# A two-layer graph network on one core: five early pieces a step in place of four, and layer 1's second operands in PSUM

## The diff under test

`GROUP_PIECES` goes from 4 to 5: each step of layer 0 gathers 20 times in place of 16, the 196 pieces make 39 full steps and one piece more, and `early_rest` does only that piece. In layer 1, three operands of VectorE move from SBUF to PSUM: `b` (copied there by ScalarE once a tile), the score weights (copied once) and the gate (written there by ScalarE). VectorE waits for the copy of `b` (`s_second`) in place of the load of `own`.

```diff
@@ -53,7 +53,7 @@
 EARLY = 8
 READY = (20, 52)
 PIECE = EARLY // 2
-GROUP_PIECES = 4
+GROUP_PIECES = 5
 
 WINDOW = 32
 SROW = RUN + EARLY
@@ -117,11 +117,12 @@
     REC_PART = -(-T // 7)
     FIRST_E = READY[0] // 2
 
-    GROUPS_E = 2 * T // GROUP_PIECES
+    GROUPS_E = -(-2 * T // GROUP_PIECES)
+    LAST_E = 2 * T - (GROUPS_E - 1) * GROUP_PIECES
     GROUPS_L0 = TPAIRS - FIRST_E
-    GROUPS_1 = T // GROUP_PIECES
-    assert FULL == T - 1 and 0 < REST and GROUPS_E * GROUP_PIECES == 2 * T and GROUPS_L0 < GROUPS_E
-    assert FIRST_E % 2 == 0 and GROUPS_1 % 2 == 0 and TPAIRS % 2 == 1
+    GROUPS_1 = T // GROUP_PIECES // 2 * 2
+    assert FULL == T - 1 and 0 < REST and GROUPS_L0 == GROUPS_E - 1
+    assert FIRST_E % 2 == 0 and TPAIRS % 2 == 1
 
 
     ROW = max(r for r in range(1, T * D // (PARTS * PCOLS) + 1) if E % r == 0)
@@ -294,7 +295,6 @@
         pre = sb("pre", [P, SLOTS, H])
         act_w = sb("act_w", [P, SLOTS, H])
         z = sb("z", [P, SLOTS])
-        gate = sb("gate", [P, SLOTS])
         msg = sb("msg", [P, SLOTS, D])
         chunk_max = sb("chunk_max", [P, D])
         run_max = sb("run_max", [P, D])
@@ -339,12 +339,18 @@
 
 
 
-        ps_pairs = [psum(f"ps_pairs{h}", [P, 2 * BANK]) for h in range(2)]
+        ps_4 = psum("ps_4", [P, 4 * BANK])
+        ps_pairs = [ps_4[:, 2 * BANK * h:2 * BANK * (h + 1)] for h in range(2)]
         ps_acc = [psum(f"ps_acc{h}", [P, BANK]) for h in range(2)]
         ps_t = psum("ps_t", [P, BANK])
         ps_y = psum("ps_y", [P, BANK])
         ps_sum, ps_u, ps_h = ps_acc[0], ps_acc[1], ps_pairs[0]
         ps_idx = ps_t[:, 0:P].bitcast(BF16)
+
+
+        ps_b = ps_4[:, BANK:3 * BANK].rearrange("p (a w) -> p a w", a=2)[:, :, 0:H]
+        gate = ps_4[:, 3 * BANK:3 * BANK + SLOTS]
+        ps_we2 = ps_4[:, 4 * BANK - H:4 * BANK]
 
 
         s_passed = sem("s_passed")
@@ -450,6 +456,7 @@
         s_ew = [sem(f"s_ew{e}") for e in range(GROUP_PIECES)]
         s_el = sem("s_el")
         s_finished = sem("s_finished")
+        s_second = sem("s_second")
         s_pre = sem("s_pre")
         s_act = sem("s_act")
         s_mirror = sem("s_mirror")
@@ -641,7 +648,7 @@
 
             def early_rest(g):
 
-                for e in range(GROUP_PIECES):
+                for e in range(LAST_E):
                     pool.wait_ge(s_ew[e], 16 * g)
                     for k in range(PIECE):
                         gather(ebuf[:, e, k, :], hA_table[0:(READY[1] + 1) * P, :],
@@ -672,8 +679,7 @@
                 for c in range(2):
                     early_gather(jj, c, READY[1])
             early_gather(TPAIRS // 2, 0, READY[1])
-            for g in range(GROUPS_L0, GROUPS_E):
-                early_rest(g)
+            early_rest(GROUPS_L0)
 
 
             with pool.If(highest_degree(pool) > RUN):
@@ -810,9 +816,10 @@
                 store_early(TPAIRS - 2, e)
             wait_alone(sp, s_x1, T - 2)
             load_nodes(T - 1, 1, REST)
-            for j in range(TPAIRS - 1, FIRST_E + GROUPS_E):
-                for e in range(GROUP_PIECES):
-                    store_early(j, e)
+            for e in range(GROUP_PIECES):
+                store_early(TPAIRS - 1, e)
+            for e in range(LAST_E):
+                store_early(TPAIRS, e)
 
 
             with sp.If(highest_degree(sp) > RUN):
@@ -1391,13 +1398,13 @@
             def pre_act(rows, i):
 
                 v.tensor_tensor(pre[:, :, :], rows[:, :, D:WROW],
-                                own_at(i, 0, H).to_broadcast([P, SLOTS, H]), ALU.add).then_inc(s_pre, 1)
+                                ps_b[:, bass.ds(i & 1, 1), :].to_broadcast([P, SLOTS, H]), ALU.add).then_inc(s_pre, 1)
 
             def weigh(w):
 
                 v.wait_ge(s_pre, w + 1)
                 v.scalar_tensor_tensor(out=act_w[:, :, :], in0=pre[:, :, :], scalar=0.0,
-                                       in1=bc_mid(we2_rows[:, :], SLOTS), op0=ALU.max, op1=ALU.mult).then_inc(s_act, 1)
+                                       in1=bc_mid(ps_we2, SLOTS), op0=ALU.max, op1=ALU.mult).then_inc(s_act, 1)
 
             def score(w):
 
@@ -1429,7 +1436,8 @@
 
             def first_chunk(i, before):
 
-                wait_alone(v, s_own, i * 16 + 16)
+
+                wait_alone(v, s_second, i + 2)
                 wait_alone(v, s_el, i * 16 + 16)
                 pre_act(early_rows_of(i, 0), i)
 
@@ -1663,7 +1671,7 @@
             for c in range(2):
                 act.wait_ge(s_ownw[c], 16 * (T // 2))
             for e in range(GROUP_PIECES):
-                act.wait_ge(s_ew[e], 16 * GROUPS_E)
+                act.wait_ge(s_ew[e], 16 * (GROUPS_E - (e >= LAST_E)))
             for i in range(3):
                 if i:
                     act.wait_ge(s_own, 16 * i)
@@ -1673,6 +1681,11 @@
                         act.wait_ge(s_el, 16 * i)
                     load_early(i, i)
 
+            def copy_b(i):
+
+                act.activation(ps_b[:, bass.ds(i & 1, 1), :], own[:, bass.ds(i & 3, 1), 0:H], ACT.Copy
+                               ).then_inc(s_second, 1)
+
             def gate_of(w):
                 act.wait_ge(s_z, w + 1)
                 act.activation(gate[:, :], z[:, :], ACT.Sigmoid, bias=be2_col[:, 0:1]).then_inc(s_gate, 1)
@@ -1696,10 +1709,12 @@
                 if before_it is not None:
                     hidden(before_it)
                 gate_of(before + 2)
+                if next_it is not None:
+                    wait_alone(act, s_own, i * 16 + 32)
+                    copy_b(i + 1)
                 if own_next or early_next:
                     wait_alone(act, s_finished, i)
                 if own_next:
-                    wait_alone(act, s_own, i * 16 + 32)
                     load_own(i + 2, (i + 2) & 3)
                 if early_next:
                     wait_alone(act, s_el, i * 16 + 16)
@@ -1711,6 +1726,9 @@
                 if next_it is not None:
                     gate_of(before + n)
 
+            act.activation(ps_we2, we2_rows[:, :], ACT.Copy).then_inc(s_second, 1)
+            act.wait_ge(s_own, 16)
+            copy_b(0)
             walk = Walk(act, "walk_act")
             gate_of(0)
             gates(0, None, False, False, 1)
```

## The program it belongs to

```python
h = relu(layernorm(x))
h_neigh = segment_sum(h[src], dst) / maximum(deg, 1)
x = x + relu(h @ W_self + h_neigh @ W_neigh + b)

h = relu(layernorm(x))
xs = h[src]
e = sigmoid(relu(concat([xs, h[dst]]) @ We1 + be1) @ We2 + be2)
m = e * xs
messages = concat([segment_max(m, dst), segment_sum(m, dst)])
x = x + relu(concat([messages, h]) @ Wn1 + bn1) @ Wn2 + bn2 + h
```

## The kernel as it stood

| what | value |
|---|---|
| median of 3 runs | 7489.15 us (7454.77 to 7496.84) |
| the profiled execution | 7449.31 us, span 7447.6 us |
| TensorE busy | 3790.4 us (51%) |
| VectorE busy | 4358.9 us (59%) |
| ScalarE busy | 1821.8 us (24%) |
| GpSimd busy | 4198.7 us (56%) |
| layer 0, 700 to 2900 us | TensorE 1623, VectorE 1341, ScalarE 1305, GpSimd 1116 us busy of 2200, granted clock 0.90 |
| layer 1, 3250 to 7400 us | TensorE 2002, VectorE 2440, ScalarE 311, GpSimd 2536 us busy of 4150, granted clock 0.50 |

### Profiler output for the unedited kernel

How to read it: one execution, slowest core, us unless ns; L and a number is a source line. 1 busy time by engine, 2 the same in 40 slices (tenths; PEclk the granted TensorE clock), 3 DMA queues, 4 the chain that set the end, 5 groups by cost and what they waited for, 6 DMA issues and landing times.

```text
span 7447.6 us, 108922 instructions
## 1 busy us (share of the span) xinstructions
PE 3790.4 (51%) x24783; PEld 3339.6 (45%) x24784; DVE 4358.9 (59%) x9411; ACT 1821.8 (24%) x3642; POOL 4198.7 (56%) x3884
## 2 busy tenths in 40 slices
PE   0006767787778780144444444544444544455551
PEld 0005656777777670133434344444444444444441
DVE  5786656666666660255655565656665655665662
ACT  5105555666666660000000000000000000000000
POOL 5226334555555557666666656666666656556555
PEclk9999888999998995555555555555555555555555
DMA  7110112232222234323232323232323233233331
GB/s 215 36 23 15 31 30 75 92 93 85 92 91 85 86 96 148 102 78 84 82 85 83 85 81 88 83 85 83 91 83 90 83 87 83 83 84 94 84 86 29
DMA packets 402220, 611.88 MB, mean 82 GB/s; under 512 B 191933, under 2 KB 274979, under 8 KB 402107
## 3 DMA queue, kind: packets, MB, share of 16 engines
q0 software_dynamic: 182688, 377.75, 18.8%
q1 hardware_dynamic: 150357, 130.12, 5.4%
q10 hardware_dynamic: 69094, 103.21, 4.6%
HBM read 470.99 MB, written 118.43 MB: 79 GB/s over the span
## 4 chain that ended last, share of the span: by engine, by line
PE 28%; issue 25%; DVE 17%; another core or an unknown queue 14%; ACT 7%; DVEq 6%; POOL 1%; ACTq 1%; SPq 0%; DMA 0%; POOLq 0%
PE ps_pairs L1772 9%; PE ps_acc L1780 8%; PE ps_acc L1750 6%; ACT counts_f L1591 5%; DVE act_w L1399 5%; DVE chunk_max L1415 3%; DVE msg L1410 2%; PE ps_acc L1849 2%; DVEq L1393 1%; DVE z L1405 1%; DVEq L1410 1%; DVE pre L1393 1%; DVEq L1475 1%; ACT hot L1541 1%
## 5 line engine op out<-in xcount | busy, mean ns | idle before, releaser
L566 POOL DMA_INDIRECT counts_f<-hA_table,stage x2496 | 2592.3, 1039 | 1672.6 <-issue 756.0
L1750 PE MATMUL ps_acc<-msg,ident 128*128 128x64 f32 (+1 forms) x4974 | 1271.6, 430 | 1222.3 <-DVE msg L1410 1024.8
L1750 PEld LDWEIGHTS ps_acc<-msg,ident 128*128 128x128 f32 x4974 | 1121.1, 326 | 1372.8 <-DVE msg L1410 710.5
L1591 ACT ACTIVATE counts_f<-ps_pairs 128x784 bf16<-128x784 f32 x1568 | 1263.6, 823 | 841.0 <-PE ps_pairs L1772 592.8
L1772 PE MATMUL ps_pairs<-hot 128*128 128x196 bf16 x6272 | 862.9, 263 | 519.5 <-ACT counts_f L1591 303.1
L1780 PE MATMUL ps_acc<-pieces_f,counts_f 128*128 128x192 bf16 x9604 | 1079.5, 255 | 6.6 <-ACT counts_f L1591 4.6
L1780 PEld LDWEIGHTS ps_acc<-pieces_f,counts_f 128*128 128x128 bf16 x9604 | 933.3, 140 | 10.6 <-issue 7.9
L1393 DVE TENSOR_TENSOR pre<-counts_f,own 128x512 f32 (+1 forms) x854 | 591.9, 693 | 512.9 <-issue 266.4
L566 POOL DMA_INDIRECT extra_f<-hA_table,estage x624 | 778.1, 1247 | 193.6 <-issue 193.6
L1678 ACT ACTIVATE gate<-z,be_col 128x4 f32<-128x4 f32 x854 | 253.1, 296 | 2581.2 <-DVE z L1405 2259.8
L1772 PEld LDWEIGHTS ps_pairs<-hot 128*128 128x128 bf16 x6272 | 552.1, 102 | 654.4 <-issue 623.1
(11 more groups left out here) (239 smaller groups left out, 3278.2 us busy)
## 6 DMA issues: line engine op xcount, KB each, us to landing
early_rows<-extra_f SPq DMA_DIRECT2D x196, 384.0 KB
counts_f<-early_rows ACTq DMA_DIRECT2D x98, 768.0 KB
counts_f<-hA_table,stage POOLq DMA_INDIRECT x2496
counts_f<-counts_f SPq DMA_DIRECT2D x78, 288.0 KB
own<-own_rows ACTq DMA_DIRECT2D x98, 128.0 KB
extra_f<-hA_table,estage POOLq DMA_INDIRECT x624
hA_table<-node ACTq DMA_DIRECT2D x98, 96.0 KB
sorted_rows<-srt SPq DMA_DIRECT2D x14, 252.0 KB, 2.7
```

The costliest lines, as they stand in the source:

```text
L566: return pool.indirect_dma_start(to, None, table, bass.IndirectOffsetOnAxis(ap=idx, axis=axis))
L1591: act.activation(counts[:, c, nodes, :].rearrange("p (b h) t -> p b (h t)", h=2), ps_pairs[g & 1][:, :].rearrange("p (b w) -> p b w", b=BA ...
L1750: return pe.matmul(ps_sum[:, 0:D], ident[:, :], rows, start=False, stop=False, skip_group_check=True)
```

## Forecast, written ahead of the run

The prediction took VectorE and stalls at tile boundaries to pace layer 1, and GpSimd alone to hold the stretch between layers. It summed 7489 - 195 + 15 + 5 - 30 = 7284 us, range 7185 to 7350.

## Measured

The edit cost 5.4% of the run time.

The change made the kernel slower: 7867.69 us (median of 10 runs, 7843.65 to 7904.19) against 7477.21 us for the kernel before (ten runs), a ratio of 1.054 with a 95% interval of 1.0506 to 1.0574. The profiled execution took 7871.97 us, its span is 7870.3 us.

What follows compares the result with a forecast made beforehand.

Steps and rivals of the forecast that it cites:

- The gathers between the layers: Between the layers: 156 of the 160 early gathers, 1.25 us apart, leave a path only GpSimd holds, saving 195 us.
- the term: Layer 0: four more gathers fit each pair's idle GpSimd time, but overrunning one tile's 19.5 us loses 10 to 20 us.
- the tail: Last step of layer 0: its longer tail was to cost about 5 us.
- the step that failed: Layer 1: gathers hardly set the pace; VectorE and stalls at tile boundaries do, so only 30 us were expected from gathers.
- The 30 us forecast as a gain from undisturbed gathers: Layer 1: undisturbed gathers were to save 30 us, with no change in VectorE's own durations.
- upper bound for freed gathers: Layer 1: at most 92 ns for each of 2276 gathers, or 209 us, if VectorE's two-SBUF-operand operations hold GpSimd up.
- The way to a slower kernel: PSUM operands cost VectorE 154 us and layer 0 stretches 78 us, giving 7526 us; chance of slower by over 0.5%: 0.04.
- The rival's other part: Layer 0 stretches by 2 us in each of 39 pairs, 78 us; chance of slower by over 0.5%: 0.04.

## Afterwards

### Why the prediction was wrong

It said 7284 us, in a range of 7185 to 7350, faster with a chance of 0.93; the kernel took 7868 us, where the kernel before takes 7477.

**The main cause.** In layer 1 the new operands freed GpSimd, and freeing GpSimd was the harm. VectorE's operations on two SBUF operands used to hold gathers back (mean 1039 ns, longest 1496); with one operand in PSUM a gather takes 946 ns, at most 1012, and runs go unhindered at 1.25 us. In such runs the small register steps by which VectorE's sequencer prepares its instructions take 0.70 us in place of some 0.05, and VectorE stands still in between: 950 slow steps in place of 190, and layer 1 takes 372 us more. That it is the pace, and not PSUM, is shown: with the whole change and a pause (an idle GpSimd operation of 0.41 us after each gather) that puts gathers 1.53 us apart in layer 1, no slow steps were left, layer 1 took 4011 us in place of 4777, and the kernel 7005 us, against 7412 for the kernel before on the same chip. The Trainium skill, "SBUF — State Buffer", section "SBUF: two separate sides", names the lock that ended: a port pair which a VectorE operation with two SBUF inputs holds against GpSimd. The traces agree that gathers get shorter without it, 946 ns in place of 1039; that the lock was of use, no page says.

**The gathers between the layers: right.** 156 gathers, 195 us, were to leave the path. From layer 0's last product to layer 1's first `pre` it went from 228 to 41 us.

**Layer 0: the term was too small by twelve times.** The prediction saw that twelve gathers and a scatter overrun one tile's 19.5 us, and allowed 10 to 20 us of lost time and 5 for the tail. It was 239 us, 6.1 us in each of 39 pairs. It asked whether GpSimd has the time, and GpSimd has; it did not ask who waits behind GpSimd. Two things did. SyncE issues the next edge windows behind the store of the fifth piece, which waits for its gathers. And signals came late here too: ScalarE's waits for nothing visible went from 33 to 208 us between 1300 and 2750 us. With the pause alone layer 0's last product moved from 3029 to 2936 us, and with the pause and the window loads ahead of the last three stores it was at 2745 (on another chip); the kernel before with the pause has it at 2751, without it at 2796 to 2809. On a third chip, with the loads ahead but no pause, it was at 3196, no earlier than the 3128 and 3214 of two kernels with the old order there.

**Layer 1: the step that failed.** "So the gathers hardly set the pace; VectorE and stalls at tile boundaries do." The first half holds for data: VectorE seldom waited for rows. The second half took the stalls for a fixed price. They were the gathers' doing, and the trace of before had the evidence: VectorE waited 577.9 us for "remote" before `msg`, with GpSimd busy in some 70% of that time and TensorE in 15%, and a 45 ns step took up to 1397 ns. With the pause and the old operands all slow steps went, and the kernel before itself became 215 us faster (7196 us in one run, against 7412). The 30 us forecast as a gain from undisturbed gathers turned into a loss of 372 because those gathers feed the stalls. Once the stalls are gone, the prediction's own upper bound for freed gathers (209 us) is nearly reached: with the pause in both kernels, layer 1 takes 4011 us with the operands in PSUM and 4212 in SBUF.

**The way to a slower kernel was the wrong one.** The prediction's rival priced 60 ns more for each operation that reads PSUM. The Trainium skill, "Perfetto Trace Analysis", section "Optimizing Scalar/DVE Operations", would bear that out: about 125 ns of access overhead for VectorE on PSUM against 60 on SBUF. Here the measurement decides otherwise: with one of two operands in PSUM `pre` took 686 ns in place of 693, `msg` 416 in place of 420. The rival's other part, 2 us a pair in layer 0, named the right place with a third of the size.

**What stays open.** By what path close gathers slow VectorE's sequencer is not found, nor at which spacing between 1.33 us (1016 slow steps) and 1.53 (none) it ends. The gathers' transfers themselves do not drag: the last of a gather's 16 semaphore writes came 2.3 us after its start, on the median, at the first place of a run and at the twentieth alike. The Trainium skill, "NOTIFIC — the notification-queue block", section "Overflow: three behaviours, one of which stalls the engine", says that the block which writes an engine's trace records can push back on its producers. The traces hint at it without settling it: of the 39,936 semaphore writes of layer 1's gathers, the trace of before holds 7,808, the trace after the change 6,171, and with the pause 20,319, so far more records are missing where the gathers follow closely. All times here come from executions that were recorded (each has its span and granted clock), so no run tells whether the slow steps, and with them the loss, would be there without the records; this was not tried.

### What to carry to other kernels

An engine that is freed runs into something: before an operand is moved to relieve GpSimd, ask what its gathers will do at full pace, and look at the sequencers' own steps, whose median of 45 ns with a maximum of 1.4 us gave this away in the trace of before. Where engines idle together with "issue" or "remote" beside a long run of gathers, try spacing the gathers out (here from 1.25 to 1.53 us; 1.33 was too little) before tuning anything else, and time both kernels without a trace too, which is missing here. And when work is added to a queue in order, look at what stands behind it, not only at whether its engine has the time.

### What the runs showed of the hardware

- With gathers of 128 rows of 768 bytes one each 1.25 us, steps of VectorE's sequencer take 0.70 us after some 6 gathers in a run (950 slow steps in layer 1); at 1.33 us the same (1016); at 1.53 us none is slow in runs of 88 (one, of 0.46 us, in a second trace). SyncE's sequencer has 168 slow steps at 1.25 us and none at 1.53; ScalarE's has 1 at 1.25, and 125 in the kernel before. All this was seen in recorded executions.
- The chips differ: the kernel before took 7412 and 7477 us in two sets of runs and 7923 in two others, and with the operands in SBUF VectorE had 190 and 206 slow steps in traces of the former and 521 in one of the latter. With the pause layer 1 took 4011 us on a chip of the first kind and 4008 on one of the second.
- VectorE's operations of 512 elements in float32 take the same time with the second operand in PSUM (686 ns) as in SBUF (693 ns), and ScalarE's gate is written to PSUM in 267 ns, to SBUF in 296.
